# An attention and mixture-of-experts block: products of one kind placed together on TensorE, and batch 2's decoding moved

## The diff under test

The order of calls changes on TensorE, VectorE and ScalarE from batch 3's attention on. On TensorE calls of one kind are placed next to each other, `encode(2)` goes into batch 3's attention, `to_spikes(0)` behind it, and `decode_part(2)` from ahead of the last two `hidden_pair` of batch 3 to behind them. The routing products of batch 2 go to other banks (`ps_t` and `ps_a`), so the logits of each batch are read in two halves, and `pe_moe` counts every `expert_out` instead of the last of a batch, so that gating an expert waits for that expert's product alone. On VectorE `router_gates(2)` comes before the gating of batch 1's experts 2 to 7, and two more experts of batch 3 are gated ahead of `z_scale(1)`. (The waits that only follow the new counts are left out of the diff.)

```diff
-        def logit_banks(b):
-            return ps_c if b in (0, 2) else ps_o
+        def logit_bank(b, h):
+            if b == 2:
+                return ps_a if h else ps_t
+            return (ps_o if b % 2 else ps_c)[:, h]
...
             pT_out(3, 0)
-            spike2(0, 0)
-            spike2(0, 1)
+            spike(2, 0)
             exps(3, 2)
             pT_out(3, 1)
             exps(3, 3)
+            spike(2, 1)
             pT_out(3, 2)
             attn_squares(3, 0)
-            spike(2, 0)
             pT_out(3, 3)
-            spike(2, 1)
+            cont_out(2)
             attn_squares(3, 1)
-            cont_out(2)
+            spike2(0, 0)
             second_exp(2)
+            spike2(0, 1)
             dec_square(0, 0)
+            hT_out(3)
             moe_out(1)
-            hT_out(3)
+            spike(3, 0)
+            spike(3, 1)
             spike2(1, 0)
             spike2(1, 1)
-            spike(3, 0)
-            spike(3, 1)
             cont_out(3)
...
                 mm = nc.tensor.matmul(ps_t[h * M:(h + 1) * M, 0:SH], w2[:, e], gated[:, e, h * SH:(h + 1) * SH],
                                           start=False, stop=(e == E - 1))
-                if e == E - 1:
-                    mm.then_inc(pe_moe, 1)
+                mm.then_inc(pe_moe, 1)
...
             turn_h(2)
-            to_spikes(0)
             turn_probs(3, 0)
             scores(3, 2)
+            encode(2, 0)
             attend(3, 0)
             turn_probs(3, 1)
             scores(3, 3)
+            encode(2, 1)
             attend(3, 1)
             turn_probs(3, 2)
-            encode(2, 0)
+            hidden_pair(1, 0)
             attend(3, 2)
             turn_probs(3, 3)
-            encode(2, 1)
+            to_cont(2)
             attend(3, 3)
-            hidden_pair(1, 0)
-            to_cont(2)
+            route(2)
+            to_spikes(0)
             expert_biases(1)
             expert_out(1, 0)
-            route(2)
             expert_out(1, 1)
             hidden_pair(1, 1)
-            decode(0, 0)
-            decode(0, 1)
             hidden_pair(1, 2)
-            expert_out(1, 2)
-            expert_out(1, 3)
-            decode(0, 2)
-            decode(0, 3)
+            for t in range(T):
+                decode(0, t)
+            for e in range(2, 6):
+                expert_out(1, e)
             hidden_pair(1, 3)
-            expert_out(1, 4)
-            expert_out(1, 5)
             hidden_pair(2, 0)
+            turn_h(3)
             expert_out(1, 6)
             expert_out(1, 7)
-            turn_h(3)
+            encode(3, 0)
+            encode(3, 1)
             to_spikes(1)
             expert_biases(2)
-            encode(3, 0)
-            encode(3, 1)
             expert_out(2, 0)
             expert_out(2, 1)
             to_cont(3)
             hidden_pair(2, 1)
             route(3)
-            decode(1, 0)
-            decode(1, 1)
-            expert_out(2, 2)
+            for t in range(T):
+                decode(1, t)
             hidden_pair(2, 2)
-            decode(1, 2)
-            decode(1, 3)
             hidden_pair(2, 3)
-            expert_out(2, 3)
-            expert_out(2, 4)
-            expert_out(2, 5)
+            for e in range(2, E):
+                expert_out(2, e)
             hidden_pair(3, 0)
-            expert_out(2, 6)
-            expert_out(2, 7)
             hidden_pair(3, 1)
             to_spikes(2)
             expert_biases(3)
-            decode_part(2, 0)
-            hidden_pair(3, 2)
             expert_out(3, 0)
             expert_out(3, 1)
+            hidden_pair(3, 2)
             hidden_pair(3, 3)
+            decode_part(2, 0)
             for e in range(2, E):
                 expert_out(3, e)
...
-                if e == 0 and b >= 1:
-                    dve.wait_ge(pe_moe, b)
+                if b >= 1:
+                    dve.wait_ge(pe_moe, E * (b - 1) + e + 1)
...
             attn_var(3, 0)
+            gate_hidden(1, 0)
+            gate_hidden(1, 1)
             mid_stats(3, 0)
-            gate_hidden(1, 0)
-            attn_var(3, 1)
-            gate_hidden(1, 1)
             router_top(2)
             router_index(2)
+            router_gates(2)
+            attn_var(3, 1)
             gate_hidden(1, 2)
-            gate_hidden(1, 3)
-            router_gates(2)
-            gate_hidden(1, 4)
-            gate_hidden(1, 5)
             mid_stats(3, 1)
+            for e in range(3, 6):
+                gate_hidden(1, e)
+            mid_norm(3, 0)
+            mid_norm(3, 1)
             gate_hidden(1, 6)
             gate_hidden(1, 7)
-            mid_norm(3, 0)
-            mid_norm(3, 1)
             dec_var(0, 0)
...
             dec_var(1, 0)
-            gate_hidden(3, 0)
-            gate_hidden(3, 1)
+            for e in range(4):
+                gate_hidden(3, e)
             z_scale(1, 0)
             z_stats(1, 0)
             z_means(1, 0)
-            for e in range(2, E):
+            for e in range(4, E):
                 gate_hidden(3, e)
-                if e == 3:
+                if e == 5:
                     dec_scale(2, 0)
-                if e == 5:
-                    dec_var(2, 0)
+            dec_var(2, 0)
             z_scale(2, 0)
```

More of the change, by code:

```diff
@@ L402, in _ @@
                     sp.wait_ge(v_gated, E * (b - 1))
-                    sp.wait_ge(pe_moe, b - 1)
+                    sp.wait_ge(pe_moe, E * (b - 1))
                 else:
@@ L583, in moe_out @@
             def moe_out(b):
-                act.wait_ge(pe_moe, b + 1)
+                act.wait_ge(pe_moe, E * (b + 1))
                 nc.scalar.activation(moeT[:, b % 2], ps_t[:, 0:SH], ACT.Identity).then_inc(a_moe, 1)
@@ L650, in _ @@
             attn_squares(0, 1)
+            pT_out(1, 1)
             exps(1, 2)
-            pT_out(1, 1)
             exps(1, 3)
@@ L823, in attend @@
                 if b == B - 1 and t == 0:
-                    pe.wait_ge(v_logit, B - 2)
+                    pe.wait_ge(v_logit, 2 * (B - 2))
                 for k in range(T):
@@ L849, in encode @@
                         pe.wait_ge(v_mid, T * (b + 2))
-                    elif b == 2:
-                        pe.wait_ge(a_c2s, HC)
                 nc.tensor.matmul(enc_bank(b, c), w_enc[:, c * P:(c + 1) * P], hT[:, b % 2],
@@ L878, in route @@
                     pe.wait_ge(d_router, 48)
+                elif b == 2:
+                    pe.wait_ge(a_pT, T * B)
                 for u in range(TH):
@@ L881, in route @@
                         half = slice(h * M, (h + 1) * M)
-                        mm = nc.tensor.matmul(logit_banks(b)[:, h, u * E:(u + 1) * E],
+                        mm = nc.tensor.matmul(logit_bank(b, h)[:, u * E:(u + 1) * E],
                                               cont[half, b % 2, u * P:(u + 1) * P], w_r[half, :], start=True, stop=True)
@@ L888, in hidden_pair @@
                     pe.wait_ge(d_w1, 32)
-                if b < 2:
+                if b == 1 and p == 0:
+                    pe.wait_ge(a_exp, T * B)
+                elif b < 2:
                     if p == 1:
                         pe.wait_ge(v_bdec, 1)
-                        pe.wait_ge(v_logit, 2 * b + 1)
+                        pe.wait_ge(v_logit, 2 * (b + 1))
                         pe.wait_ge(a_c2s, HC * b)
@@ L902, in hidden_pair @@
                     elif p == 2:
-                        pe.wait_ge(v_logit, B)
+                        pe.wait_ge(v_logit, 2 * B)
                     else:
@@ L922, in expert_biases @@
                     pe.wait_ge(d_w2, 32)
-                if b + 2 < B:
+                if b == 0:
                     pe.wait_ge(a_pT, T * (b + 3))
+                elif b == 1:
+                    pe.wait_ge(v_logit, 2 * (B - 2) + 1)
                 else:
@@ L993, in decode @@
                     pe.wait_ge(a_c2s, HC * (b + 1))
-                if t == 0:
-                    pe.wait_ge(a_cont, b + 3)
+                if b == 0 and t == 0:
+                    pe.wait_ge(v_logit, 2 * (B - 1))
+                elif t == 0:
+                    pe.wait_ge(a_cont, B)
                 last = any(t == t1 - 1 for _, t1 in parts(LN_DEC, b))
@@ L1067, in _ @@
             pe.wait_ge(v_wdec, 8)
-            pe.wait_ge(v_logit, 1)
+            pe.wait_ge(v_logit, 2)
             for c in range(HC):
@@ L1242, in router_top @@
                     dve.wait_ge(d_router, 48)
[L1243 to L1247, removed]
+                for h in range(2):
+                    nc.vector.tensor_tensor(logits[:, i, h * TH:(h + 1) * TH],
+                                            logit_bank(b, h)[:, 0:TH * E].rearrange("p (u e) -> p u e", u=TH),
+                                            br_all[:, :].unsqueeze(1).to_broadcast([P, TH, E]),
+                                            ALU.add).then_inc(v_logit, 1)
+                dve.wait_ge(v_logit, 2 * (b + 1))
                 for t in range(T):
```

## What the kernel has to compute

```python
x = x + _layernorm(attention(_layernorm(x)))       # one head of 128, softmax over 512 tokens
x = x + _layernorm(ffn(_layernorm(x)))

def ffn(inputs_embeds, ...):                       # D=128, H=256, M=64, E=8, K=2, EH=128
    spikes_enc = jax.nn.sigmoid(inputs_embeds @ W_enc + b_enc)
    flat = spikes_enc.reshape(b * s, -1)
    cont = flat @ W_s2c + b_s2c
    probs = jax.nn.softmax(cont @ Wr + br, axis=-1)
    topk_w, topk_idx = jax.lax.top_k(probs, K)
    topk_w = topk_w / jnp.sum(topk_w, axis=-1, keepdims=True)
    gate = jnp.sum(jax.nn.one_hot(topk_idx, E, dtype=cont.dtype) * topk_w[..., None], axis=1)
    h = jax.nn.relu(jnp.einsum('tm,emh->eth', cont, W1) + b1[:, None, :])
    y = jnp.einsum('eth,ehm->etm', h, W2) + b2[:, None, :]
    expert_out = jnp.einsum('etm,te->tm', y, gate)
    spikes_moe = jax.nn.sigmoid(expert_out @ W_c2s + b_c2s)
    decoded = spikes_moe.reshape(b, s, -1) @ W_dec + b_dec
    return _layernorm(decoded, ln_g, ln_b)
```

## The kernel as it stood

| | before |
|---|---|
| time, median of 3 runs | 129.09 us |
| time of the profiled execution | 128.96 us |
| its span in the trace | 127.1 us |
| TensorE busy (PE) | 120.1 us, 94% |
| VectorE busy (DVE) | 91.7 us, 72% |
| ScalarE busy (ACT) | 60.5 us, 48% |
| GpSimd busy (POOL) | 34.7 us, 27% |
| mean granted clock of TensorE | 0.994 |
| chain that ended last, by engine | PE 70%, DVE 11%, ACT 5%, DMA 4%, POOL 3% |

### One profiled run, no edit

One profiled execution on the slowest core, in us unless ns is written; L12 is line 12 of the kernel. 1 busy time (PEld: TensorE's weight loads), 2 busy tenths in 40 slices (PEclk: granted clock), 3 DMA queues, 4 the chain that ended last, 5 costly groups with the idle time before them and its releaser, 6 DMA issues.

```text
span 127.1 us, 2496 instructions
## 1 busy us (share of the span) xinstructions
PE 120.1 (94%) x814; PEld 80.0 (63%) x814; DVE 91.7 (72%) x390; ACT 60.5 (48%) x179; POOL 34.7 (27%) x71
## 2 busy tenths in 40 slices
PE   6999999999999999999999999999999999999940
PEld 2756785769638677755466776765548755864830
DVE  0858986996379625689765855899775986979873
ACT  1557765548646486303548662012552432281830
POOL 4422635232222003304000034402321311343361
PEclk9999999999999999999999999999999999999997
DMA  3548810000000039400000394002940029802022
GB/s 118 136 102 229 217 57 0 0 0 3 0 5 0 5 111 365 189 8 0 0 0 5 115 376 179 0 5 86 410 179 0 2 81 352 313 9 83 3 85 83
DMA packets 9371, 12.43 MB, mean 98 GB/s; under 512 B 3169, under 2 KB 5998, under 8 KB 9358
## 3 DMA queue, kind: packets, MB, share of 16 engines
q1 hardware_dynamic: 8782, 12.14, 27.9%
q10 hardware_dynamic: 576, 0.13, 0.5%
HBM read 11.16 MB, written 1.11 MB: 97 GB/s over the span
## 4 chain that ended last, share of the span: by engine, by line
PE 70%; DVE 11%; ACT 5%; DMA 4%; POOL 3%; issue 2%; POOLq 1%; SPq 0%; DVEq 0%
PE ps_o L826 11%; PE ps_s L801 10%; PE ps_t L934 7%; PE ps_t L813 5%; PE ps_s L913 4%; PE ps_ac L913 4%; POOL rstd L436 3%; PE ps_o L852 3%; DMA gate_all<-gates 3%; PE ps_ac L852 3%; PE ps_ac L774 2%; PE ps_ac L870 2%; PE ps_ac L784 2%; PE ps_t L752 2%; DVE gated L1304 2%
## 5 line engine op out<-in xcount | busy, mean ns | idle before, releaser
L436 POOL TENSOR_TENSOR rstd<-var_eps,minus_half 128x2 f32<-128x2 f32 (+1 forms) x32 | 24.9, 779 | 82.6 <-DVE var_eps L1188 41.3
L826 PEld LDWEIGHTS ps_o<-v,probsT 128*128 128x128 f32 x128 | 15.5, 192 | 4.8 <-ACT probsT L554 4.8
L826 PE MATMUL ps_o<-v,probsT 128*128 128x128 f32 x128 | 17.7, 281 | 0.3 <-ACT probsT L554 0.3
L934 PE MATMUL ps_t<-gated,w 128*64 128x256 f32 x128 | 17.1, 390 | 0.0
L549 ACT ACTIVATE probs<-ps_s,neg_max 128x512 f32<-128x512 f32 x16 | 11.0, 687 | 11.9 <-DVE neg_max L1211 11.8
L801 PE MATMUL ps_s<-xnT,yT 128*128 128x512 f32 x32 | 16.2, 600 | 0.0
L1211 DVE TENSOR_REDUCE neg_max<-ps_s 128x1 f32<-128x512 f32 x16 | 11.0, 690 | 5.5 <-PE ps_s L801 5.4
L934 PEld LDWEIGHTS ps_t<-gated,w 128*64 128x64 f32 x128 | 7.9, 136 | 7.4 <-DVE gated L1304 2.5
L1304 DVE SCALAR_TENSOR_TENSOR gated<-ps_s,b_minus,gate_all 128x512 f32<-128x512 f32 x14 | 10.0, 745 | 2.9 <-PE ps_s L913 2.2
L554 ACT ACTIVATE probsT<-ps_t 128x512 f32<-128x512 f32 x16 | 9.5, 594 | 2.6 <-PE ps_t L813 2.5
L813 PEld LDWEIGHTS ps_t<-ident,probs 128*128 128x128 f32 x64 | 7.3, 141 | 4.6 <-ACT probs L549 2.5
(11 more groups left out here) (203 smaller groups left out, 220.2 us busy)
## 6 DMA issues: line engine op xcount, KB each, us to landing
gate_all<-gates SPq DMA_DIRECT2D x12, 512.0 KB, 6.2
gate_all<-gates SPq DMA_DIRECT2D x8, 256.0 KB, 3.5
x_in<-in_L_attn_x SPq DMA_DIRECT2D x3, 256.0 KB, 3.6
w<-in_L_ffn_W SPq DMA_DIRECT2D x3, 256.0 KB, 4.3
out<-x_out SPq DMA_DIRECT2D x3, 256.0 KB, 2.0
x_in<-in_L_attn_x SPq DMA_DIRECT2D x2, 128.0 KB, 2.4
out<-x_out SPq DMA_DIRECT2D x2, 128.0 KB, 1.7
w_enc<-in_L_ffn_W_enc SPq DMA_DIRECT2D x1, 128.0 KB, 2.3
```

Of the source, the lines that this page charges most:

```text
L436: nc.gpsimd.tensor_tensor(rstd[part], var_eps[part], minus_half[:, t0:t1], ALU.pow).then_inc(g_rstd[n], 1)
L826: mm = nc.tensor.matmul(attn_out(t), probsT[:, b % 2, t, k], v[:, b % 2, k], start=(k == 0), stop=(k == T - 1))
L934: mm = nc.tensor.matmul(ps_t[h * M:(h + 1) * M, 0:SH], w2[:, e], gated[:, e, h * SH:(h + 1) * SH], start=False, stop=(e == E - 1))
```

## Measured

Run time went up by 0.62%.

| | before | after |
|---|---|---|
| time, median of 6 runs | 129.01 us (128.58 to 129.28) | 129.86 us (129.58 to 131.76) |
| ratio, 95% interval | | 1.0062 (1.0044 to 1.0080) |
| PE, DVE, ACT, POOL busy in the profiled execution | 120.1, 91.7, 60.5, 34.7 us | 120.2, 92.0, 60.8, 34.7 us |

What follows compares the result with a forecast made beforehand. The chain behind batch 1's last norm on VectorE sets the end: 107.5 - 0.75 + 1.4 = 108.15, + 6.6 + 1.3 = 116.05 against 115.69 us, so about 0.4 us later: 129.5 us, likely 128.3 to 130.5.

Steps and rivals of the forecast that it cites:

- The way of the loss: VectorE, ScalarE, GpSimd: behind batch 1's last norm, a chain to batch 2's scaling and addition moves the end about 0.4 us.
- 6.6 + 1.3 = 7.9 us: From batch 1's last norm: 6.6 us until batch 2's squares end, about 1.3 us waiting for GpSimd's power with handovers.
- The cost of the two gatings: VectorE: two more gatings of batch 3 ahead of batch 1's last norm, 0.7 us each, 1.4 us together.
- the start of batch 1's norm: VectorE: batch 1's last norm starts at 107.5 - 0.75 + 1.4 = 108.15 us, against 107.50 before.
- a gain of 0.75 us in front: TensorE: about five fewer kind changes ahead of batch 3's routing bring that batch's gates 0.75 us earlier.
- late gates: VectorE: gates of batch 3's units 2 and 3 landing late would add to the end's 0.4 us; no size given.
- The changes of kind on TensorE: TensorE, batch 1's routing to the end: some 28 changes instead of 40, about 0.15 us each, up to 1.8 us saved.
- The strongest way to the other side: Not slower: batch 3's routing 1.5 us earlier instead of 0.75, about 128.6 us; chance of over 0.2% faster 0.33.
- Its premise: Batch 2's gates are made some 3 us earlier in the new order, helping bring batch 3's routing forward.

Runs made afterwards that it cites:

- 130.26 us: Changed kernel with batch 2's squares ahead of batch 1's norm, batch 2's power first, GpSimd's batch 1 addition cut to two columns: third of four runs, median 129.44 us.

## Afterwards

### Why the kernel became slower, and what the prediction had right and wrong

The main cause is the order on VectorE: the change gates experts 2 and 3 of batch 3 ahead of batch 1's last norm. With these two gatings alone put back behind the norm, the changed kernel took 128.58 us instead of 129.86: they cost 1.3 us. With these two gatings moved ahead of the norm, the kernel before took 133.22 us instead of 129.01 (there TensorE also stood still for 2.04 us and then ran at a lower clock), and 131.29 us instead of 129.31 (ratio 1.0114, 1.0030 to 1.0197) with batch 2's variance behind the last gating too, as in the change. The rival cause, the decoding of batch 2 behind the last pairs of hidden units, is not it: with the decoding put back alone the kernel still took 129.87 us. Where the norm is early again, the late decoding and the late variance together cost 0.65 us (128.58 against 127.93 us).

Point by point:

- **The way of the loss, forecast as a chain from batch 1's norm to the end, held.** Behind the scaling of batch 1 come GpSimd's power, ScalarE's norm of batch 1 (1.65 us), batch 2's squares (1.02 us) and another power (1.03 us), for which VectorE waits 1.13 us where gatings had filled the gap. The forecast gave it 6.6 + 1.3 = 7.9 us, and it took 8.06. VectorE added batch 2 at 122.15 us, ahead of batch 3's variances at 123.21, so the delay reached the end whole. That the chain runs through ScalarE was shown by taking batch 2's squares ahead of batch 1's norm: batch 2's scaling then started 7.01 us behind batch 1's. The kernel still took 129.85 us, because GpSimd's addition for batch 1 now ran beside that scaling, which took 2.19 us instead of 1.13; with that addition cut to two columns (batch 1 is then stored without it) the scaling took 1.13 us again.
- **The cost of the two gatings was mis-sized, and with it the start of batch 1's norm.** The forecast was a gain of 0.75 us in front and a cost of 1.4 us for two gatings, so a norm 0.65 us later. Counted from batch 1's routing the norm starts 1.63 us later (44.80 against 43.17 us). The gain in front came as forecast: with the two gatings put back behind it, the norm starts at 42.42 us, 0.75 us earlier than before. So the two gatings cost 2.38 us instead of 1.4, and 2.24 us (44.63 against 42.39) between the two kernels with the decoding early. Of the 2.38 us, 1.33 are the gatings themselves. Another 0.49 us VectorE stood still for the gates of experts 2 and 3, which landed only 8.5 us after VectorE began its last step on them (109.11 against 100.63 us); in the kernel before, the norm filled that time. Most of the rest is that the gating of expert 1, which waits for the gates' transfer as well, came only 0.28 us earlier than before in this execution, though the gating ahead of batch 3's routing came 0.85 us earlier. The forecast named late gates as something that would add, and put no number in the sum.
- **A gain was left out of the sum.** The change also swaps two calls of ScalarE in batch 1's attention (`pT_out(1, 1)` now stands ahead of `exps(1, 2)`; the diff above does not show it), and TensorE's wait of 0.30 us there (at 27.19 us in the kernel before) is gone. In five traces with this part (not those of 131.76 and 130.26 us), batch 1's routing starts at 63.72 to 64.00 us instead of 64.33 in the trace of the kernel before. With 1.5 us lost behind that routing and 0.3 to 0.6 us won ahead of it, a loss of 0.9 to 1.2 us is explained, against 0.85 us between the medians. What the swap alone is worth was not tried. So 129.5 us was near 129.86 partly because this gain covered part of the mis-sized start.
- **The changes of kind on TensorE held.** Forecast were 0.15 us each and up to 1.8 us in all. Groups of eight matmul instructions took 1.01 to 1.06 us behind another kind and 0.86 us behind their own. From batch 1's routing to the last product TensorE took 57.74 us before and, with the norm first, 56.41 us, in which it waits 0.60 us that it did not before. With the norm first and the decoding early, the kernel with the kinds together took 127.93 us, ratio 0.9921 (0.9894 to 0.9948), 1.1 us less than before. Of this, 0.8 us lie behind batch 1's routing, where the kinds were placed together; the rest lies ahead of it, where the swap on ScalarE is. The order of the last stage took all of it and 0.85 us more.
- **The strongest way to the other side,** batch 3's routing 1.5 us earlier, did not come: it was 0.85 us, as above. Its premise did: VectorE's last step on batch 2's gates began 15.96 us behind batch 1's routing instead of 19.42, 3.5 us earlier.

### What to carry to other kernels

When calls are reordered on the busiest engine, look at what each other engine now does ahead of the head of the last chain: two operations of 0.7 us, moved in front of a norm that heads an 8 us chain over three engines, cost 1.3 us, more than all that the reordering won. An operation that waits for a transfer belongs behind work that does not, and work that needs nothing is worth keeping for the gap while another engine computes a few numbers: here the last two gatings filled GpSimd's power. Test such changes one call at a time: here two kernels differ both in the decoding and in batch 2's variance, and the 0.65 us between them cannot be shared out.

### What the runs showed of the hardware

- GpSimd's addition held up VectorE's scaling. Four scalings of 128x128 took 1.13 us alone and 2.19 us beside a GpSimd addition of 1.27 us; the longest of the four took 1401 ns, the median 344. This is the line L1330 of VectorE in the changed kernel with batch 2's squares ahead of batch 1's norm on ScalarE and batch 2's power ahead of the addition on GpSimd (count, duration in ns as min/median/max, start, form):

```profile
L1330 DVE SCALAR_TENSOR_TENSOR z<-z,rstd,b_all x4: 336/344/1401, 115.6 to 117.4; 128x128 f32<-128x128 f32 x4
```

  The long one ran from 115.86 to 117.26 us, beside GpSimd's addition (115.85 to 117.12 us), and the others were not slowed. The addition itself took 1.27 us as in the changed kernel. The Trainium skill, "SBUF — State Buffer", section "Who interferes with whom", says that a VectorE instruction with two inputs in SBUF contends with a GpSimd instruction that reads SBUF; the scaling reads two such inputs, and this trace agrees.
- In the kernel before with the two gatings ahead of the norm, TensorE stood still for 2.04 us. Behind that its granted clock was 0.62 and 0.53 in the two windows of 2 us that followed, though it was busy in them throughout; then it was 1.00 again. Four products in the second of them took 1.23 us instead of 0.70 us, so this wait cost more than its own length.
